# Two expert tiles picked out of SBUF by TensorE, with a sorted gate and a new numbering of the tiles

### What is the reference?

```
xf     = layernorm(x)                                  # 625 x 256
probs  = softmax(xf @ gate_w + gate_b)                 # 625 x 8
top2_vals, top2_idx = top_k(probs, 2)
cw     = zeros(625, 8).at[rows, top2_idx].add(top2_vals)
for e in range(8):                                     # W1: 256 x 512, W2: 512 x 256
    h  = gelu(xf @ W1[e] + b1[e], approximate=False)
    y  = h @ W2[e] + b2[e]
    acc = acc + cw[:, e, None] * y
out    = x + acc
```

### Which lines change?

Tiles 0 to 7 are now the first 128 pairs of expert 0 to 7, and the pairs beyond 128 of each expert follow in tiles from 8 on; so experts of tiles 0 and 1 are known without the routing. For these two tiles VectorE builds float32 one-hots straight from the rank sums, and TensorE multiplies `x2n` in SBUF with them, which yields the transposed tile with no store, gather or transpose. ScalarE evicts these tiles (x, hidden rows) and does their Gelu with fixed biases. Gathers begin with tile 2. The gate's two best experts come from `max` and `max_index` (sorted lists of 8) instead of a ladder of reduces and comparisons; the softmax weights are computed after the slots; `x2n` is written before the Exp. The 0/1 matrix of places is built from float16 operands. Most of the `keep_warm` calls go.

```diff
+TURNED = 2
...
-            for g in range(XTILES):
+            sp.sem_inc(tiles_here, TURNED)
+            for g in range(TURNED, XTILES):
                 sp.wait_ge(tile_in[g], 16)
                 sp.sem_inc(tiles_here, 1)
             sp.sem_inc(tiles_here, 2)
...
-                    out=x_all[:, g * C:(g + 1) * C] if g else x_rows[:, :], out_offset=None, in_=x2n_rows[:, :],
+                    out=x_all[:, g * C:(g + 1) * C] if g > TURNED else x_rows[:, :], out_offset=None, in_=x2n_rows[:, :],
                     in_offset=bass.IndirectOffsetOnAxis(ap=token_i[:, g:g + 1], axis=0)).then_inc(tile_in[g], 16)
 
-            for g in range(AHEAD):
+            for g in range(TURNED, TURNED + AHEAD):
                 gather(g)
...
+                if g + TURNED + AHEAD < XTILES:
+                    gather(g + TURNED + AHEAD)
...
-            act.wait_ge(logits_ready, 1)
-            nc.scalar.activation(prob[:, :, :], prob[:, :, :], ACT.Exp).then_inc(exp_ready, 1)
-
-
             act.wait_ge(shift_ready, 1)
             for t in range(NT):
                 nc.scalar.activation(x2n[:, t, :], acc[:, t, :], ACT.Identity, bias=shift[:, t:t + 1],
                                      scale=rstd[0:R, t:t + 1]).then_inc(x2n_ready, 1)
+
+
+            act.wait_ge(logits_ready, 1)
+            nc.scalar.activation(prob[:, :, :], prob[:, :, :], ACT.Exp).then_inc(exp_ready, 1)
+
+
+
+            nc.scalar.activation(warm[:, 0:1], eps_c[:, :], ACT.Gelu).then_inc(warmed, TURNED)
+
+            def first_xT(g, bank, rows):
+                act.wait_ge(x_turned, g + 2)
+                nc.scalar.copy(rows[:, :, :],
+                               ps[:, bank, 0:KC * 128].rearrange("p (m r) -> p m r", m=KC)).then_inc(xT_copied, 1)
+
+            def first_hidden(g, bank):
+                act.wait_ge(up_ps, g + 1)
+                if g:
+                    act.wait_ge(h_turned, g)
+                nc.scalar.copy(h_rows[:, :], ps[:, bank, 0:HID]).then_inc(up_copied, 1)
+
+            def first_gelu(g):
+                act.wait_ge(h_turned, g + 1)
+                for m in range(MC):
+                    b = COL_FB1 + g * MC + m
+                    nc.scalar.activation(hT_t[:, m, :], ps[:, 1, m * 128:(m + 1) * 128], ACT.Gelu,
+                                         bias=cols_sb[:, b:b + 1]).then_inc(gelu_ready, 1)
+
+            act.wait_ge(warmed, TURNED)
+            first_xT(0, 2, xT_t)
+            first_hidden(0, 0)
+            first_xT(1, 4, xT_second)
+            first_gelu(0)
+            first_hidden(1, 7)
+            first_xT(2, 2, xT_t)
+            first_gelu(1)
...
-            with act.Fori(0, n_tiles - 1) as g:
+            with act.Fori(TURNED, n_tiles - 1) as g:
...
-            then(nc.vector.tensor_reduce(red[:, :], logit[:, :, :], AX.X, ALU.max))
-            step = mark(per_row(rank1[:, :, :], logit[:, :, :], red, ALU.is_equal))
-            per_row(prob[:, :, :], logit[:, :, :], red, ALU.subtract).then_inc(logits_ready, 1)
...
+            for t in range(NT):
+                last = nc.vector.max(sorted_v[:, t, :], logit[:, t, :])
+            then(last)
+            nc.vector.tensor_tensor(prob[:, :, :], sorted_v[:, :, :], sorted_v[:, :, 0:1].to_broadcast([R, NT, NX]),
+                                    ALU.subtract).then_inc(logits_ready, 1)
+            for t in range(NT):
+                last = nc.vector.max_index(order[:, t, :], sorted_v[:, t, :], logit[:, t, :])
+            then(last)
+            then(nc.vector.tensor_tensor(tops[:, :, :, :],
+                                         iota[0:R, 0:NX].unsqueeze(1).unsqueeze(1).to_broadcast([R, 2, NT, NX]),
+                                         order[:, :, 0:2].rearrange("p t j -> p j t").unsqueeze(3).to_broadcast([R, 2, NT, NX]),
+                                         ALU.is_equal))
             nc.vector.tensor_tensor(sel[:, :, :], top1, top2, ALU.add).then_inc(sel_ready, 1)
...
+            then(nc.vector.scalar_tensor_tensor(first_key[:, :, :],
+                                                ps[0:R, 5, 0:NT * NX].rearrange("p (t e) -> p e t", e=NX)[:, 0:TURNED, :], 1.0,
+                                                sel[:, :, 0:TURNED].rearrange("p t e -> p e t"), ALU.add, ALU.mult))
+            for g in range(TURNED):
+                nc.vector.tensor_tensor(oh_first[:, g, :, :],
+                                        cst_sb[0:R, CST_DST + 1:CST_DST + 129].unsqueeze(1).to_broadcast([R, NT, 128]),
+                                        first_key[:, g, :].unsqueeze(2).to_broadcast([R, NT, 128]),
+                                        ALU.is_equal).then_inc(first_slots, 1)
...
 
             seen(places)
-            nc.vector.tensor_tensor(oh_place[:, :, :], iota[0:R, :].unsqueeze(1).to_broadcast([R, 2 * NT, 128]),
-                                    place_i[:, :].unsqueeze(2).to_broadcast([R, 2 * NT, 128]), ALU.is_equal)
+            places = mark(nc.vector.scalar_tensor_tensor(place_2[:, :, :], tile_i[:, :].unsqueeze(2).to_broadcast([R, 2 * NT, 2]),
+                                                         -128.0, rank_f[:, :].unsqueeze(2).to_broadcast([R, 2 * NT, 2]),
+                                                         ALU.mult, ALU.add))
             seen(step)
-            then(nc.vector.tensor_reduce(base_f[:, :], base_of[:, :, :], AX.X, ALU.add))
-            then(nc.vector.tensor_tensor(tile_f[:, :], tile_i[:, :], base_f[:, :], ALU.add))
+            step = mark(nc.vector.tensor_reduce(base_f[:, :], base_of[:, :, :], AX.X, ALU.add))
+            own = mark(nc.vector.scalar_tensor_tensor(own_tile[:, :, :], tile_i[:, :].rearrange("p (j t) -> p j t", j=2), 0.0,
+                                                      order[:, :, 0:2].rearrange("p t j -> p j t"), ALU.is_equal, ALU.mult))
+            late = mark(nc.vector.tensor_scalar(later[:, :], tile_i[:, :], 0.0, None, ALU.is_gt))
+            seen(own)
+            own = mark(nc.vector.tensor_tensor(own_tile[:, :, :], own_tile[:, :, :],
+                                               tile_i[:, :].rearrange("p (j t) -> p j t", j=2), ALU.add))
+            seen(late)
+            step = mark(nc.vector.scalar_tensor_tensor(base_f[:, :], base_f[:, :], NX - 1.0, later[:, :], ALU.add, ALU.mult))
+            seen(places)
+            nc.vector.tensor_tensor(pairs(oh_place, 128),
+                                    iota16[0:R, :].rearrange("p (k j) -> p k j", j=2).unsqueeze(1).to_broadcast([R, 2 * NT, 64, 2]),
+                                    place_2[:, :, :].unsqueeze(2).to_broadcast([R, 2 * NT, 64, 2]), ALU.is_equal)
+            seen(step)
+            then(nc.vector.tensor_tensor(tile_f[:, :], own_tile[:, :, :].rearrange("p j t -> p (j t)"), base_f[:, :], ALU.add))
...
+            dve.wait_ge(slots_ps, 1)
+            then(nc.vector.tensor_scalar(token_2[:, :], ps[:, 3, 0:XTILES], -1.0, 0.0, ALU.add, ALU.max))
+            nc.vector.tensor_scalar(token_i[:, :], token_2[:, :], 1, None, ALU.logical_shift_right).then_inc(tokens_ready, 1)
...
+            then(nc.vector.scalar_tensor_tensor(end_e[:, :], base_e[:, :], float(NX), more_e[:, :], ALU.add, ALU.add))
...
+            dve.wait_ge(exp_ready, 1)
+            then(nc.vector.tensor_reduce(den[:, :], prob[:, :, :], AX.X, ALU.add))
+            then(nc.vector.reciprocal(den[:, :], den[:, :]))
+            then(nc.vector.tensor_tensor(wtop[:, :, :], prob[:, :, 0:2].rearrange("p t j -> p j t"),
+                                    den[:, :].unsqueeze(1).to_broadcast([R, 2, NT]), ALU.mult))
...
-            copy_xT(0)
-            copy_x(1)
-            copy_up(0)
-            copy_xT(1)
-            copy_x(2)
-
-            with dve.Fori(0, n_tiles - 1) as g:
+            copy_y(0)
+            copy_x(3)
+            copy_up(2)
+            copy_xT(3)
+            copy_x(4)
+            copy_y(1)
+
+            with dve.Fori(TURNED, n_tiles - 1) as g:
...
+            pe.sem_inc(x_copied, TURNED)
...
-            keep_warm(18, 6)
-            pe.wait_ge(place_ready, 1)
...
-            keep_warm(15, 6)
...
-            keep_warm(7, 6)
...
-            pe.wait_ge(tile_in[0], 16)
-            turn_x(None)
-            keep_warm(3, 6)
-            up(0, expert_of(0))
-            turn_x(1)
-            keep_warm(3, 6)
...
+            def first_tile(g, k, bank):
+                for t in range(NT):
+                    last = nc.tensor.matmul(ps[:, bank, k * 128:(k + 1) * 128], x2n[0:R, t, k * 128:(k + 1) * 128],
+                                            oh_first[:, g, t, :], start=(t == 0), stop=(t == NT - 1))
+                return last
+
+            def first_up(g, rows, bank):
+                pe.wait_ge(xT_copied, g + 1)
+                for k in range(KC):
+                    last = nc.tensor.matmul(ps[:, bank, 0:HID], rows[:, k, :],
+                                            arena[:, g * EXPERT + k * HID:g * EXPERT + (k + 1) * HID],
```

(124 more changed lines are left out.)

### What does the profiler show before the change?

How to read it: one execution, slowest core, us unless ns; L and a number is a source line. 1 busy time by engine, 2 the same in 40 slices (tenths; PEclk the granted TensorE clock), 3 DMA queues, 4 the chain that set the end, 5 groups by cost and what they waited for, 6 DMA issues and landing times.

```text
span 201.6 us, 4162 instructions
## 1 busy us (share of the span) xinstructions
PE 178.6 (89%) x1293; PEld 117.6 (58%) x1294; DVE 127.7 (63%) x369; ACT 97.2 (48%) x201; POOL 57.7 (29%) x76
## 2 busy tenths in 40 slices
PE   3999999999999999899788986799999999989530
PEld 1566556765555566677568754357677766656410
DVE  2789899899999797227668497235555444544310
ACT  3345574778796875200212632055766566662200
POOL 2088840020100000000000002705555566655533
PEclk9999999999999999999999799999999999999955
DMA  5939900000140000699801221301223331233320
GB/s 131 294 53 332 314 6 0 3 2 3 28 184 3 0 0 5 219 366 370 297 0 57 75 89 41 106 26 16 46 43 69 52 52 33 42 62 56 57 35 6
DMA packets 14478, 18.00 MB, mean 89 GB/s; under 512 B 2474, under 2 KB 11231, under 8 KB 14335
## 3 DMA queue, kind: packets, MB, share of 16 engines
q1 hardware_dynamic: 11343, 14.22, 21.8%
q0 software_dynamic: 2832, 3.51, 10.0%
q10 hardware_dynamic: 288, 0.07, 0.2%
HBM read 15.24 MB, written 3.12 MB: 91 GB/s over the span
## 4 chain that ended last, share of the span: by engine, by line
PE 44%; DMA 29%; DVE 10%; issue 8%; ACT 5%; POOL 1%; SPq 1%; POOLq 0%; DVEq 0%; ACTq 0%
DMA out_dram<-A_space,dest_i 23%; PE ps L1254 8%; PE ps L1235 7%; PE ps L1269 6%; PE ps L1371 5%; PE ps L1385 4%; DMA x2n_rows<-y 3%; PE ps L1486 2%; DMA x_sb<-x_dram 2%; DVE ss L853 2%; PE ps L1305 2%; DVE acc L811 2%; DMA gT<-x2n_rows,token_i 2%; PE ps L1291 1%; PE ps L1204 1%
## 5 line engine op out<-in xcount | busy, mean ns | idle before, releaser
L574 ACT ACTIVATE arena<-ps,ones_c 125x626 f32<-125x626 f32 x40 | 29.3, 782 | 10.8 <-PE ps L1254 10.8
L527 POOL DMA_INDIRECT out_dram<-A_space,dest_i x14 | 22.3, 1590 | 30.1 <-DMA out_dram<-A_space,dest_i 22.5
L1501 PE MATMUL ps<-arena,hT_uT 128*128 x112 | 27.7, 392 | 3.3 <-DVE y_rows L1151 3.2
L705 ACT ACTIVATE hT_uT<-ps,cols_sb 128x128 f32<-128x128 f32 x56 | 16.0, 368 | 28.8 <-PE ps L1494 28.8
L1486 PE MATMUL ps<-arena,yT 128*128 x56 | 26.6, 597 | 0.6 <-issue 0.3
L1501 PEld LDWEIGHTS ps<-arena,hT_uT 128*128 128x128 f32 x112 | 20.4, 192 | 6.9 <-issue 4.7
L511 POOL DMA_INDIRECT gT<-x2n_rows,token_i x1 | 1.3, 1297 | 70.8 <-DMA x2n_rows<-y 70.8
L1311 PE MATMUL ps<-zeros 128*128 128x313 bf16 x93 | 17.6, 341 | 3.5 <-DMA cst_sb<-cst_dram 3.5
L791 DVE TENSOR_TENSOR arena<-arena,w 128x630 f16<-128x630 f16 (+1 forms) x48 | 20.5, 467 | 0.0
L700 ACT ACT_TABLE_LOAD x13 | 16.7, 1283 | 7.3 <-issue 6.6
L1254 PE MATMUL ps<-qkT 32*125 32x313 f32 x160 | 18.7, 472 | 0.4 <-ACT arena L574 0.2
(11 more groups left out here) (212 smaller groups left out, 270.7 us busy)
## 6 DMA issues: line engine op xcount, KB each, us to landing
arena<-fw_dram SPq DMA_DIRECT2D x16, 512.0 KB, 7.9
qk_space<-fb_dram SPq DMA_DIRECT2D x1, 1024.0 KB, 4.5
wqkv_sb<-wqkvT_dram SPq DMA_DIRECT2D x2, 384.0 KB, 5.7
out_dram<-acc SPq DMA_DIRECT2D x5, 125.0 KB
x2n_rows<-y SPq DMA_DIRECT2D x5, 125.0 KB
gw_sb<-gw_dram SPq DMA_DIRECT2D x2, 256.0 KB, 5.0
x_sb<-x_dram SPq DMA_DIRECT2D x2, 224.0 KB, 3.8
cst_sb<-cst_dram SPq DMA_DIRECT2D x1, 433.0 KB, 5.3
```

Of the source, the lines that this page charges most:

```text
L527: nc.gpsimd.indirect_dma_start(out=out[:, :], out_offset=bass.IndirectOffsetOnAxis(ap=dest_i[:, g:g + 1], axis=0), in_=y_all[:, g * C:(g + ...
L574: nc.scalar.activation(P[:, n % SLOTS, :, 0:HALF], ps[0:R, b:b + 2, 0:HALF], ACT.Square, bias=ones_c[0:R, 0:1]).then_inc(squares_ready, 1)
L705: nc.scalar.activation(hT_t[:, m, :], ps[:, 1, m * 128:(m + 1) * 128], ACT.Gelu, bias=b).then_inc(gelu_ready, 1)
L1501: last = nc.tensor.matmul(ps[:, 3, 0:C], hT_t[:, m, :], arena[:, bass.ds(e * EXPERT + (KC * HID + m * C), C)], start=(m == 0), stop=(m == ...
```

### How fast was the old version?

| what | before |
|---|---|
| time, median of 3 | 203.93 us |
| the profiled execution: its time, its span | 203.56 us, 201.6 us |
| PE, DVE, ACT, POOL busy | 178.6, 127.7, 97.2, 57.7 us |
| granted TensorE clock over the span, mean | 0.967 |
| granted clock 114.1 to 117.9 us, 117.9 to 137.3 us, 190 to 201.6 us | 0.68, 1.00, 0.57 |
| share of the chain that ended last: adding scatter DMA | 23% |
| scatter: time to landing, min / median / max | 3.1 / 3.7 / 4.0 us |
| turn of hidden rows, down, of one tile | 0.66, 1.89 us |
| slot sums, weight sums on TensorE | 0.41, 0.43 us |

### Did it help?

Change in run time: -2.9%.

| | before | after |
|---|---|---|
| time, median of 4 runs each | 203.9 us | 197.93 us (197.7 to 198.16) |
| ratio, 95% interval | | 0.9711 [0.9692, 0.9731] |
| profiled execution: time, span | 203.56, 201.6 us | 197.91, 195.9 us |
| profiled execution: first and last scatter start | 138.12, 196.86 us | 132.12, 190.75 us |
| from the first to the last scatter start (13 intervals) | 58.74 us | 58.63 us |

What follows compares the result with a forecast made beforehand. It took the chain of 14 scatter-adds, which can only be started earlier, to set the end: first scatter 5 us earlier, about 1 us given back by tiles 1 and 2, net 4.1 us, so 199.8 us, range 198.2 to 202.0.

Steps and rivals of the forecast that it cites:

- this chain sets the end: Output scatters: 14 scatter-adds, each waiting for the one before, set the end; the second follows the first after 4.66 us.
- the pick and the gate: Ahead of tile 0's products: rank sums end at about 117.1 us, one-hots at 118.1, ten picking matmuls (2.45 us) at 120.6.
- Sort instead of ladder: In the gate: sorting in place of the long ladder brings the end of the rank sums from 117.96 to about 117.1 us.
- First scatter 5 us earlier: At tile 0's weighted rows: written at about 132 us instead of 137.2, so the first scatter is issued 5 us earlier.
- TensorE's work in order: Between picking tile 0 (120.6 us) and its down product: TensorE runs turns, ups and sums in order until about 129 us.
- Tiles 1 and 2 give 1 us back: Behind the first scatter: tiles 1 and 2 follow at about 5 us each, slower than the scatters, losing about 1 us.
- The way to a slower kernel: First tiles: fewer warm-ups, clock may halve, TensorE's 13 us doubles, first scatter near 140, about 206 us; chance of slower 0.08.

### Why was the prediction right in its mechanism and short by 1.9 us?

**Main cause of the gain.** The end of this kernel is the start of the first scatter plus 14 scatter-adds in a row; the change moved that start from 138.12 to 132.12 us and left the spacing almost alone (58.74 and 58.63 us from the first to the last start). With the first scatter held until tile 1 was written, and nothing else altered, the kernel took 203.03 us instead of 197.93, while the weighted rows were written at the same pace (53.82 us from the first to the last write in both). The prediction said that this chain sets the end and can only be started earlier, and that holds.

**Where the 6 us come from.** Three parts act together. With the quicker gate alone, on the kernel before, the time was 202.88 us: 0.9 us, because the gather of tile 0 still waited for the stores of the normalised rows (landed at 121.95 us, tokens ready at 121.11), and the way through DRAM took 9.3 us from the last normalised row to the tile. With the whole change except that VectorE did the first tiles' five evictions (copies from PSUM to SBUF), it was 200.99 us, or 200.76 with one of the five moved behind tile 0's rows: about 2 more for tiles picked from SBUF and the new numbering, which were not tested apart. With those evictions on ScalarE, 197.93: another 2.8 to 3.1. The prediction priced the pick and the gate, and took the evictions on ScalarE for granted; added in this order, they are as large a part as the pick. They pay because picking brings the first tiles' evictions into the time in which VectorE is still computing lists and weights; before, VectorE had been idle for 2.0 us when the first eviction came.

**Sort instead of ladder: priced at 0.9 us ahead of the rank sums, and right.** The rank sums ended at 116.69 us instead of 117.96, 1.27 earlier; 0.38 of that is the clock (below), which leaves 0.89. With the ladder put back in the changed kernel the time was 199.3 us, 1.4 more: the choice of experts was ready 0.8 us later, and the weights took two more small operations.

**First scatter 5 us earlier: it was 6.0, and half of the miss is here.** The prediction summed TensorE's work in order: tile 0 picked at 120.6 us, the first down product at "about 129", the rows of tile 0 written at 132, against 137.2 before. Its own terms add up to 128.5 and, with the 3.0 us behind, to 131.5, which is 5.7 us earlier; rounding 128.5 to 129 and 5.2 to 5 lost 0.7. The rows were written at 131.23, but that the terms came within 0.3 us of this is partly luck, since two errors cancel. TensorE's queue was done with tile 1's up product at 127.05 us, where the terms give 128.1. It then waited 0.96 us for VectorE's weights, a wait that the sum put at nothing without a reason, and the down product began at 128.28. So the step that failed in the mechanism is that TensorE's queue sets this start: VectorE's sequence does, by way of the weight sums, behind which the down product stands in TensorE's program. Five evictions more on VectorE delayed the down product by 2.09 us.

**The clock in the profiled executions.** In the one of the kernel before, the granted clock was 0.50 (1.2 GHz) from 113.5 to 116.5 us; in the one after it was 1.00 (2.4 GHz) there. The last gate matmuls took 1.01 and 0.62 us, so about 0.4 us of the 6.0 between these two traces is the clock and not the change. The executions profiled with the scatter held and with the ladder put back also showed 0.50 there, so it occurs with the change and without it; how often in the timed runs isn't known.

**Tiles 1 and 2 give 1 us back: they did not, the other half of the miss.** They were expected about 5 us apart, slower than the scatters, with no row for it; in the trace before, the rows of the first three tiles were 4.1 us apart. They were written 4.60 and 4.24 us apart, and the scatters started 4.66 and 4.35 apart. Tile 1 was just in time. The concern itself was sound: with the evictions on VectorE and tile 0's rows put first there, tile 1 came late and the second scatter started 5.23 us behind the first instead of 4.77, which took 0.46 of the 0.80 us that tile 0 had won. This term and the rounded sum are the 1.9 us, about one each.

**The way to a slower kernel: with fewer warm-up matmuls the clock falls to half, and the first scatter comes near 140.** It did not come: the granted clock was 1.00 (2.4 GHz) from 113 to 132 us in the kernel after, where real products fill what the dummy ones did (TensorE busy 12.99 of the 14 us from 118 to 132, 10.24 before).

**The page's chain after the change.** It names TensorE at 80% of the span. Holding the first scatter alone cost 5.1 us, so it is not TensorE; the chain ties the 11th scatter (177.76 us) to the 12th tile's rows (176.99), while its own were written at 172.89. The Trainium skill, Perfetto Trace Analysis, section "Identifying the Most-Contended Engine", warns that the matmul busy share is not a good measure of how close one is to the most that TensorE could do. No run here measures that distance; what this case shows is a TensorE that is busy for 89% of the span before and after, with the end set elsewhere.

### What carries over to other kernels?

When the end is a row of dependent transfers, look for what the first one waits for, and price a change by how much earlier it starts; then check that the second and third item arrive within one transfer interval. A sum along one engine's queue is only good if each input is ready when its turn comes: ask it of every term, and round at the end. Here, taking a store and a gather out of the path paid in full only with the new work's evictions on an idle engine; on VectorE, whose sequence sets the start, they took back 2.8 to 3.1 of the 6 us. Test a chain that names a busy engine by delaying one transfer.

### What did the runs show of the hardware that was not expected?

- Five `max` on 125x8 took 0.44 us in all, and five `max_index` (a load and a find each) ran from 114.85 to 115.62 us, 0.77: the sorted choice, from biased logits to selection, took 1.91 us against 2.80 for the ladder in the kernel before, where three operations of the softmax lay between, and 2.80 for the ladder put back without them.
- The one-hot of 125x1280 took 0.82 us from float16 operands and 1.49 from float32 and int32.
- ScalarE evicted 128x256 and 128x512 float32 from PSUM in 0.37 and 0.59 us, VectorE in 0.42 and 0.69.
- Dummy matmuls ahead of real ones can cost time where the clock is low: with the scatter held, sixteen of them took 3.70 us at mostly 0.50 (2.29 at 1.00 in the kernel after), and the rank sums behind them started 0.95 us after their input was ready.
- The sum of the 13 scatter intervals lay between 58.4 us (ladder put back) and 59.8 us (gate alone) over the profiled executions, with the same 14 transfers; differences below a microsecond in the end can come from there.
